# A graph network on one core: the last layer's count products for ten source blocks moved among layer 2's groups, over 352 of 391 groups

**Profile.** The page is one execution under the profiler, slowest core; times in us unless marked ns, Lnnn a source line. Parts: engine busy times, 40 slices in busy tenths (PEclk is TensorE's granted clock), DMA queues, the critical chain, the costliest instruction groups (busy, mean ns, idle before and its releaser), DMA issues. The chain is left out here.

```text
span 5125.9 us, 71950 instructions
## 1 busy us (share of the span) xinstructions
PE 3748.2 (73%) x23226; PEld 2629.8 (51%) x23241; DVE 2417.3 (47%) x6491; ACT 1982.1 (39%) x3534; POOL 3688.0 (72%) x3878
## 2 busy tenths in 40 slices
PE   6665787777678676599957666767777777677997
PEld 3364676564444443345435555555556565564443
DVE  6576997666655555334333233333333333333222
ACT  4511355556666666212114333333333343431000
POOL 6777677777777777677707777777777777775774
PEclk8855556657765767699979999999999999988998
DMA  8721233333333333488823222323333333326886
GB/s 283 295 52 36 60 108 116 105 106 109 112 117 105 121 104 119 124 295 277 278 87 83 80 80 79 83 79 83 84 83 83 82 87 82 87 80 203 281 276 193
DMA packets 485191, 666.23 MB, mean 130 GB/s; under 512 B 137277, under 2 KB 335224, under 8 KB 476643
## 3 DMA queue, kind: packets, MB, share of 16 engines
q1 hardware_dynamic: 294001, 451.54, 25.5%
q0 software_dynamic: 122848, 181.25, 14.9%
q10 hardware_dynamic: 67986, 28.96, 2.1%
HBM read 479.21 MB, written 187.16 MB: 130 GB/s over the span
## 5 line engine op out<-in xcount | busy, mean ns | idle before, releaser
L1297 POOL DMA_INDIRECT layer_msg<-snd_table,idx_src x1536 | 1456.6, 948 | 589.7 <-issue 462.9
L1297 POOL DMA_INDIRECT layer_msg<-rel_table,idx_rel x1440 | 1390.4, 966 | 467.5 <-issue 427.3
L2182 PE MATMUL layer_sum_ps<-layer_sel,layer_msg 128*128 128x128 f32 (+13 forms) x6720 | 980.8, 295 | 959.1 <-DVE layer_hidden_acc L1751 549.2
L2182 PEld LDWEIGHTS layer_sum_ps<-layer_sel,layer_msg 128*128 128x128 f32 (+2 forms) x6720 | 889.3, 210 | 1122.2 <-issue 1068.8
L1549 ACT CAST early_room<-layer_unit_ps 128x700 fp8e4<-128x700 f32 (+4 forms) x1035 | 860.8, 885 | 699.5 <-PE layer_unit_ps L2241 581.9
L2241 PE MATMUL layer_unit_ps<-layer_hot_room,layer_low_hot 128*128 128x200 bf16 (+6 forms) x4500 | 810.9, 342 | 207.0 <-ACT early_room L1549 115.2
L1739 DVE TENSOR_TENSOR layer_msg<-layer_pre_ps,layer_msg 128x512 f32<-128x512 f32 x392 | 271.2, 692 | 1272.5 <-DMA layer_msg<-snd_table,idx_src 1185.6
L2260 PE MATMUL layer_panel_ps<-layer_piece,layer_pairs 128*128 128x504 fp8e4 (+3 forms) x3136 | 699.7, 378 | 27.8 <-DMA layer_piece<-counts 27.8
L1297 POOL DMA_INDIRECT layer_msg<-h_table,idx_src x576 | 552.9, 960 | 229.1 <-issue 171.0
L2241 PEld LDWEIGHTS layer_unit_ps<-layer_hot_room,layer_low_hot 128*128 128x128 bf16 x4500 | 452.8, 135 | 482.9 <-ACT early_room L1549 326.9
L1874 DVE TENSOR_SCALAR layer_hot_room<-count_iota,frame_key 128x392 bf16<-128x392 f16 (+6 forms) x2250 | 587.2, 328 | 0.0
(11 more groups left out here) (278 smaller groups left out, 3304.7 us busy)
## 6 DMA issues: line engine op xcount, KB each, us to landing
layer_piece<-counts SPq DMA_DIRECT2D x48, 1575.0 KB
rel_table<-first_rows SPq DMA_DIRECT2D x98, 512.0 KB, 4.9
counts<-early_room SPq DMA_DIRECT2D x32, 1543.5 KB, 5.7
layer_attr<-in_edge_attr_dram SPq DMA_DIRECT2D x766, 64.0 KB
layer_piece<-counts SPq DMA_DIRECT2D x24, 1600.0 KB
layer_piece<-counts SPq DMA_DIRECT2D x18, 1562.5 KB
layer_rcv<-rcv_table SPq DMA_DIRECT2D x396, 64.0 KB, 1.9
counts<-early_room SPq DMA_DIRECT2D x16, 1568.0 KB, 5.7
```

Source lines behind the costliest of these rows:

```text
L1297: nc.gpsimd.indirect_dma_start(msg[g][:, u, 0:2 * D if dense else width], None, of, bass.IndirectOffsetOnAxis(ap=idx[:, at:at + 1], axis=0 ...
L2182: last = nc.tensor.matmul(sum_ps[g % 2][0:rows, 0:span], msg[g][:, u, 0:rows], sel[j][:, u, 0:span], start=u == 0, stop=u == TILES - 1)
```

**Old kernel.**

- median of 3 runs: 5118.44 us (5118.41 to 5123.08)
- the profiled execution: span: 5125.9 us
- its mean granted TensorE clock: 0.821 of full speed
- PE (TensorE matmul) busy: 3748.2 us, 73%
- PEld (TensorE weight load) busy: 2629.8 us, 51%
- DVE (VectorE) busy: 2417.3 us, 47%
- ACT (ScalarE) busy: 1982.1 us, 39%
- POOL (GpSimd) busy: 3688.0 us, 72%
- moved by DMA: 666.23 MB, mean 130 GB/s

**Task.**

```python
h = relu(layernorm(x))
x = x + segment_sum(einsum('ni,rio->rno', h, w_rel)[edge_type, src], dst) + b + h @ w_loop      # layer 0
x = x + concat([h, segment_sum(h[src], dst)], 1) @ W.T + b                                      # layer 1
m = relu(concat([h[src], h[dst], edge_attr], 1) @ W1 + b1) @ W2 + b2                            # layer 2
x = x + segment_sum(m, dst) / max(degree, 1) + h @ Wn + bn
m = concat([h[src], edge_attr], 1) @ W1 + b1                                                    # layer 3
x = x + concat([h, segment_sum(m, dst)], 1) @ W2 + b2
```

**Modification.**

- Layer 3 takes 352 groups by counts where it took 312, and gathers 40 groups fewer. For it, layer 0 counts 336 more tiles of edges (19 more strips of destination columns, 2352 columns from node 7880 on). Layer 1 is left at 312 groups.
- Layer 3's products for source blocks 0 to 9 are taken out of it. A block's new rows are at hand in layer 2, and there each of the 21 panels of counts is loaded for that block's 7 windows (a "unit", 7 matmuls of up to 504 columns), multiplied between two of layer 2's groups, and added to layer 3's accumulator in two VectorE additions. There are 210 units, at most one per group, over groups 115 to 371. Layer 3 streams the counts of the last 28 of 98 windows alone.
- Layer 2's sums are as wide as the span of destinations of their group (8 to 80 columns for almost all groups) where they were 128 wide.
- The panel sums of layers 1 and 3 are added to the accumulator straight from PSUM by two VectorE additions, without ScalarE's copy of the low half.
- The accumulator of layer 3 is cleared during layer 2; layer 2's normalisation uses parts of `stage` as room.

The core of the diff (`...` marks what is left out):

```diff
+TAIL_STRIPS = 4 * ((126, 4 * (((7, 1, 18),),)),) + ((112, 3 * (((7, 1, 16),),)),)
+TAIL_NODE = 7880
 DENSE_1 = 312
+DENSE_3 = 352
 DENSE_EDGES = DENSE_1 * GE
-DENSE_CH = -(-DENSE_1 // P)
+TAIL_EDGES = (DENSE_3 - DENSE_1) * GE
+DENSE_CH = -(-DENSE_3 // P)
...
-PIECES, PIECE = 4, 25
...
+DONE_BLOCKS = 10
+
+
+SEQUENCES = {1: list(range(HEAD_PANELS))[::-1], 3: list(range(len(PANELS)))[::-1]}
...
-    FIRST = DENSE_1 // PER if dense else EARLY // PER if build else 0
+    DENSE = {1: DENSE_1, 3: DENSE_3}.get(layer, 0)
+    FIRST = EARLY // PER if build else DENSE // PER
...
+    PIECES, PIECE = (4, 25) if layer == 1 else (2, 2 * KW)
+    ROW0 = 0 if layer == 1 else DONE_BLOCKS * KW
+    SEQUENCE = SEQUENCES.get(layer, [])
+    STEPS = PIECES * CUTS * len(SEQUENCE) if dense else NG
     PARTS = 11
-    PART_STEPS = (((0,), (), (1, 2, 3, 4), (), (5, 6), (7, 8), (9, 10)) if dense else
+    PART_STEPS = (((0,), (), (1, 2)) if final else
+                  ((0,), (), (1, 2, 3, 4), (), (5, 6), (7, 8), (9, 10)) if dense else
                   tuple((part,) for part in range(PARTS)))
-    SPREAD = STEPS - 2 * PIECES * CUTS if dense else STEPS
+    SPREAD = STEPS - 2 * PIECES * CUTS if layer == 1 else STEPS
...
+    unit_at, unit_list = {}, []
+    if mlp:
+        at = 0
+        for b in range(DONE_BLOCKS):
+            at = max(at, min(q for q in parts_at if parts_at[q][1] == b) + 8)
+            for n in range(len(PANELS)):
+                unit_at[at] = len(unit_list)
+                unit_list.append((b, n, at))
+                at += 1
+        assert at <= STEPS
+    UNIT_RING, PAIR_RING = 3, 3
...
+                def load_unit(u):
+                    b, n, _ = unit_list[u]
+                    cols, held, _, at = PANELS[n]
+                    of = counts[at:at + held * P * HI * cols].rearrange("(s p w) -> p s w", s=held, p=P)
+                    if u >= UNIT_RING:
+                        sp.wait_ge(unit_ready, u - UNIT_RING + 1)
+                    sp.dma_start(unit[u % UNIT_RING][:, 0:held * KW * cols].rearrange("p (s w) -> p s w", s=held),
+                                 of[:, :, b * KW * cols:(b + 1) * KW * cols]).then_inc(unit_in[u % UNIT_RING], 16)
...
+                    loads_due = list(range(len(unit_list)))
                     for q in range(NG):
                         if q % PER == 0:
                             bases = load_ordered(SP_ENGINE, q)
                         load_attr_group(q)
                         load_rcv_group(q, bases[q % PER])
+                        while loads_due and max(unit_list[loads_due[0]][2] + 2, 4) <= q:
+                            load_unit(loads_due.pop(0))
+                    for u in loads_due:
+                        load_unit(u)
...
-                        k = z // (PIECES * CUTS) - 1
-                        if z % (PIECES * CUTS) == 0 and 0 <= k < len(PANELS):
-                            cols = PANELS[SEQUENCE[k]][0] * PANELS[SEQUENCE[k]][1]
-                            act.wait_ge(piece_done, PIECES * CUTS * (k + 1))
-                            if k >= 2:
-                                act.wait_ge(combined, k - 1)
-                            nc.scalar.copy(low_sums[k % 2][:, 0:cols], panel_ps[k % 2][D:P, 0:cols]
-                                           ).then_inc(low_copied, 1)
...
+                if final:
+                    dve.sem_inc(cleared, 1)
+                else:
+                    nc.vector.memset(acc[0:sums, :], 0.0).then_inc(cleared, 1)
...
-                    sums_at = panel_sums[k % 2][:, 0:w]
                     to = acc[0:D, node:node + w]
-                    dve.wait_ge(low_copied, k + 1)
-                    dve.wait_ge(frame_added, 2 * k)
-                    nc.vector.tensor_tensor(sums_at, panel_ps[k % 2][0:D, 0:w], low_sums[k % 2][:, 0:w],
-                                            ALU.add).then_inc(combined, 1)
+                    dve.wait_ge(piece_done, PIECES * CUTS * (k + 1))
+                    if k:
+                        dve.wait_ge(frame_added, k)
+                    nc.vector.tensor_tensor(to, to, panel_ps[k % 2][D:P, 0:w], ALU.add).then_inc(panel_low, 1)
+                    dve.wait_ge(panel_low, k + 1)
+                    nc.vector.tensor_tensor(to, to, panel_ps[k % 2][0:D, 0:w], ALU.add).then_inc(combined, 1)
                     dve.wait_ge(combined, k + 1)
-                    nc.vector.tensor_tensor(sums_at.bitcast(I32), sums_at.bitcast(I32),
-                                            keep[0:D, 0:1].to_broadcast([D, w]), ALU.bitwise_and
-                                            ).then_inc(frame_added, 1)
-                    dve.wait_ge(frame_added, 2 * k + 1)
-                    nc.vector.tensor_tensor(to, to, sums_at, ALU.add).then_inc(frame_added, 1)
+                    nc.vector.tensor_tensor(to.bitcast(I32), to.bitcast(I32), keep[0:D, 0:1].to_broadcast([D, w]),
+                                            ALU.bitwise_and).then_inc(frame_added, 1)
...
+                def clear_next(part):
+                    w = ACC_W // 4
+                    nc.vector.memset(next_acc[0:D, part * w:(part + 1) * w], 0.0).then_inc(next_cleared, 1)
+
+                def add_unit(u):
+                    _, n, _ = unit_list[u]
+                    cols, held, node, _ = PANELS[n]
+                    w = cols * held
+                    to = next_acc[0:D, node:node + w]
+                    if u == 0:
+                        dve.wait_ge(next_cleared, 4)
+                    dve.wait_ge(unit_ready, u + 1)
+                    if u:
+                        dve.wait_ge(unit_added, u)
+                    nc.vector.tensor_tensor(to, to, unit_ps[D:P, 0:w], ALU.add).then_inc(unit_low, 1)
+                    dve.wait_ge(unit_low, u + 1)
+                    nc.vector.tensor_tensor(to, to, unit_ps[0:D, 0:w], ALU.add).then_inc(unit_added, 1)
...
+                        if q - 1 in unit_at:
+                            add_unit(unit_at[q - 1])
                         if q + 3 < NG:
                             select_group(q + 3)
                         if 0 < q <= NG:
-                            add_sums((q - 1) // PER, (q - 1) % PER, bases[(q - 1) % PER])
+                            add_sums((q - 1) // PER, (q - 1) % PER, bases[(q - 1) % PER], span_of(q - 1))
+                        if 20 <= q < 60 and q % 10 == 0:
+                            clear_next(q // 10 - 2)
...
+                def multiply_unit(u):
+                    b, n, _ = unit_list[u]
+                    cols, held, _, _ = PANELS[n]
+                    if n == 0:
+                        pe.wait_ge(pair_low, b + 1)
+                    if u:
+                        pe.wait_ge(unit_added, u)
+                    pe.wait_ge(unit_in[u % UNIT_RING], 16 * (u // UNIT_RING) + 16)
+                    of = unit[u % UNIT_RING][:, 0:held * KW * cols].rearrange("p (s h c) -> p s h c", s=held, h=KW)
+                    for k in range(KW):
+                        last = nc.tensor.matmul(unit_ps[:, 0:held * cols].rearrange("p (s c) -> p s c", s=held),
+                                                pair_of(b)[:, k, :, :].rearrange("p t f -> p (t f)"), of[:, :, k, :],
+                                                start=k == 0, stop=k == KW - 1)
+                    last.then_inc(unit_ready, 1)
...
+                        if q in unit_at:
+                            multiply_unit(unit_at[q])
                         if q < NG:
-                            sum_up(q // PER, q % PER)
+                            sum_up(q // PER, q % PER, span_of(q))
```

More of the change, by code:

```diff
@@ L95, in lay_out @@
 def lay_out():
-    panels, strips, frames, runs, node, tile, at = [], [], [], [], 0, 0, 0
-    for cols, shapes in PANEL_STRIPS:
+    panels, strips, frames, runs, node, tile, at, gap = [], [], [], [], 0, 0, 0, 0
+    for n, (cols, shapes) in enumerate(PANEL_STRIPS + TAIL_STRIPS):
+        if n == len(PANEL_STRIPS):
+            node, gap = TAIL_NODE, -tile % P
         panels.append((cols, len(shapes), node, at))
@@ L103, in lay_out @@
                 assert width <= WIDEST
-                if runs and runs[-1][1:3] == (width, tiles):
+                if runs and runs[-1][1:3] == (width, tiles) and n != len(PANEL_STRIPS):
                     runs[-1] = runs[-1][:3] + (runs[-1][3] + count, runs[-1][4])
                 else:
-                    runs.append((node, width, tiles, count, tile))
+                    runs.append((node, width, tiles, count, tile + gap))
                 for _ in range(count):
@@ L113, in lay_out @@
             at += P * HI * cols
-    return panels, strips, frames, runs, node, tile, at
-PANELS, STRIPS, FRAMES, RUNS, DENSE_NODES, COUNT_TILES, TABLE = lay_out()
+    return panels, strips, frames, runs, tile, at, gap
+PANELS, STRIPS, FRAMES, RUNS, COUNT_TILES, TABLE, LIST_GAP = lay_out()
+HEAD_PANELS = len(PANEL_STRIPS)
+HEAD_TILES = FRAMES[STRIPS[sum(len(shapes) for _, shapes in PANEL_STRIPS)][2]][3]
+HEAD_CH = (HEAD_TILES + LIST_GAP) // P
```

(23 more changed lines are left out.)

141 lines of the change are left out of this document (81 added, 60 removed).

**Estimate beforehand.** The prediction took layer 3 to be bound by its stream of counts, then by GpSimd's gathers, and layer 2 by gathers: 5118 - 215 + 25 + 45 + 5, about 4978 us, between 4915 and 5040 us.

**After the run.** Run time went down by 3.5%.

The changed kernel takes 4935.6 us (median of 4 runs, 4935.0 to 4949.6) where the kernel before takes 5120.8 us in the same session: a ratio of 0.9645, 95% interval 0.9633 to 0.9657, or 185 us less.

What follows compares the result with a forecast made beforehand.

Steps and rivals of the forecast that it cites:

- Layer 3 is held by its stream of counts, 350 us at 289 GB/s.: Layer 3 before: about 101 MB of counts at 289 GB/s take 350 us; after the change, 37 MB take 130 us.
- Then GpSimd sets the stage; -215 us.: Layer 3 after: static gathers fall from 366 to 163 us, saving 203 us, plus 12 us guessed: -215 us.
- The 12 us that I guessed: Layer 3: guessed saving from no longer clearing the accumulator and from most of the load of pairs going.
- about 4.5 us of 5.0 a group, it fits; +25 us.: Layer 2: TensorE's 3.4 us a group plus a 1.6 us unit, less narrower sums, fits under gathers; +25 us for disturbance.
- My 25 us for disturbance: Layer 2: TensorE catching up slowly after node parts, and loads of 93 MB disturbing the gathers, cost +25 us.
- Narrower sums give back up to 0.5 us.: Layer 2: narrower sums save TensorE up to 0.5 us a group, against 1.6 us added by a unit.
- VectorE becomes the limit between 640 and 900 us, +35 to +60 us; later there is room.: Layer 0: 336 more tiles make VectorE, already busy 226.6 of 260 us, the limit there; +45 us in the sum.
- 30 us more in 300: Layer 0, later part: TensorE, at 220 of 300 us, gains about 30 us and stays just below the gathers.
- Setup and lists: "+5 us": Setup and lists: the change adds 5 us.
- The way to the other side: TensorE limits layer 0 and layer 2's unit groups at 5.6 us a group: +320 us, about 5220 us; slower given 0.05.

**Why the prediction was right, and which of its terms missed.**

**The outcome.** The change made the kernel 185 us faster (5120.8 to 4935.6 us, ratio 0.9645); I had forecast 4978 us with 4915 to 5040 us as the range, so direction and range held, and the gain of 140 us was too small by a quarter.

**The main cause.** Layer 3, the last stage, had two limits of nearly the same length, and the change lifts both at once. Before, TensorE was busy 395 of the last 481 us, 348 us of it multiplying 98 windows of counts, while GpSimd needed 320 gathers at 1.25 us, 400 us. After, 28 windows and 160 gathers are left, and the stage fell from 480.4 to 246.6 us. Each half alone is worth little or less than nothing: with the products moved but the old counts, the kernel took 5091.1 us (30 us less than before; the stage 445.8 us, held by its gathers); with the new counts but no products moved, it took 5240.1 us (119 us more than before; the stage 547.6 us, TensorE busy 489 of it). Together they give 185 us. The 30 us of the first half are the distance between the two paths before. In seven profiles the kernel ends 36 us after the start of its last product or 16 us after that of its last gather, whichever is later; before, these were 5126 and 5093 us, 33 us apart, and the stage became 35 us shorter. Both halves keep the change's smaller edits (panel sums added straight from PSUM, the accumulator cleared earlier), which no run takes out, so their share in the 30 us is not shown apart.

**"Layer 3 is held by its stream of counts, 350 us at 289 GB/s."** The wrong engine, with a number that happened to fit. 289 GB/s was what TensorE asked for, not what the DMA engines could do. With the new counts, no products in layer 2, every second product of layer 3 left out and all loads kept, TensorE waited 137.5 us for counts, the DMA engines moved 329 GB/s (337 in the like run with eight blocks moved), and the stage shrank from 548 to 498 us. So TensorE's work was the limit and the loads stood about 10% behind it; the kernel before was not run this way, but it too waited only 13.6 us for counts. The miss showed where I relied on bytes: with eight blocks' products moved, I counted 200 us of loads against 201 us of gathers and expected 0 to 15 us; TensorE had 239.8 us of products, sums and projections, and the kernel took 48 us more than with ten blocks. For the forecast itself the slip cost little, and that was luck, since both pairs of numbers (101 MB and 1568 products, 37 MB and 588 products) gave the same 350 and 130 us. The Trainium skill, "TensorE: Matmul & The Clock Gate", section "Step-by-step: what each phase is for", says that the array takes in one column of the moving operand per cycle. By that, the 496 columns that a product has on average with the new counts (10,408 over 21 panels) take 207 ns at 2.4 GHz (an estimate from that page); the traces agree, with 443.2 us for 2058 products, 215 ns each, at a mean granted clock of 0.93 in that stage. The Trainium skill, "DMA: Bandwidth & Descriptors", section "Where 436 GB/s comes from", puts the limit of one core's traffic with HBM near 358 GB/s. The 329 and 337 GB/s reached with half of TensorE's products gone lie nearer to it than 289, but the traces do not bear it out as a ceiling: the kernel before moved 395 GB/s between 120 and 180 us, most of it stores from SBUF to DRAM.

**"Then GpSimd sets the stage; -215 us."** Right in kind: after the change 160 gathers run from 4730.8 to 4931.4 us with 2.4 us of waits for TensorE between them. The term measured -233.8 us, and its parts moved otherwise than I had them. From the first to the last gather the stage lost 201.6 us (402.2 to 200.6); I had 203, from 1.27 us a gather and 160 fewer, where the trace of before gives 1.25 us (360.5 us for 288), so 200. The 12 us that I guessed for clearing the accumulator and loading the pairs did not come: the first gather starts 29.1 us after layer 2's last one before and 30.1 us now. In their place 33 us were gained at the end of the stage, which I had left unchanged: before, TensorE's last product started at 5089.6 us, 13 us after the last gather, and the end came 49 us after that gather; now it comes 16 us after it.

**Layer 2 takes in the products: "about 4.5 us of 5.0 a group, it fits; +25 us."** It fits, and the term was too large: +5.1 us (1923.4 to 1928.5 us), of which 4.7 are gathers that took 947 instead of 944 ns in this one execution. With wide sums and all the products the layer took 1925.1 us, with no products there 1921.4 us. Between 4200 and 4500 us TensorE's busy time rose to 286 of 300 us, 4.8 us of every 5.0, and the gathers kept their rate, with GpSimd busy for 227 of 300 us. What paid for the 210 units (each the 7 products of one block with one panel) was idle time: between 3300 and 4500 us TensorE's waits for VectorE ahead of its sums fell from 344 to 43 us and VectorE's waits for gathered rows from 741 to 449 us, while GpSimd's waits for TensorE stayed at 4 us. Eight message buffers stand between GpSimd and the sums; whether fewer would have let the late groups reach it was not tried. My 25 us for disturbance were a guess against a measured 2 to 7.

**"Narrower sums give back up to 0.5 us."** Missed. With the sums 128 columns wide again the kernel took 4939.2 us, the same. In the same 300 us the matmuls are busy 62.1 us narrow and 64.1 us wide. The weight load ahead of each takes about 195 ns at either width and is a likely reason; no run changed it. Where layer 2 runs without the products (3000 to 3300 us), narrow sums even came with a mean granted clock of 0.77 and TensorE busy 248 us, where wide ones had 0.97 and 205 us: part of that stretch runs at 1.2 GHz. The Trainium skill, "TensorE: Matmul & The Clock Gate", section "Weight-path perf modes — Fast Weight Load (FWL) and DoubleRow", says that the fast weight load is off for FP32. The trace agrees: the same 128x128 weights load in 195 ns as fp32 for these sums and in 99 ns as fp16 for the products.

**Layer 0: "VectorE becomes the limit between 640 and 900 us, +35 to +60 us; later there is room."** Right in size and in the engine, and only partly in the place: +36.3 us. VectorE was busy 257 of 260 us there, but three windows of 100 us between 454 and 854 us hold 21 gathers (26 us) fewer than their counterparts before, and 17 of these 21 lie between 454 and 654 us, ahead of the stretch that I had named. In that earlier stretch VectorE was busy for 99 of 100 us in one window already in the kernel before, the window with the fewest gathers of the layer. The path is VectorE's 0/1 matrices, then TensorE's counts and sums, then a free message buffer: GpSimd's waits for TensorE over layer 0 rose from 30.5 to 57.4 us. From about 900 us on the gathers ran at nearly the old rate. TensorE's "30 us more in 300" came to 15: from 900 to 2100 us its busy time rose from 861 to 922 us. Without the added counts the same stretch of layer 0 took 1842.4 us, 41 us less.

**Setup and lists: "+5 us".** Too small: +16.2 us. 13.5 us of it go with the added counts (layer 0's first gather starts at 254.2 us with them, at 240.7 without). The first node stage ends with GpSimd's queue: its last list gather starts at 242.9 us against 229.9, and layer 0 begins 11 us later in both. Six gathers of lists and rows are added to that queue, 7.5 us at 1.25 us each; where the other 6 us come from stays open.

**The way to the other side.** I had feared 5.6 us a group in layers 0 and 2 with TensorE as the limit. It did not happen in either: after 900 us and throughout layer 2 the rate stayed at about 5.0 us a group.

**What to carry to other kernels.**

When two limits of a stage are close, follow each to the end of the kernel (here the last product plus 36 us and the last gather plus 16 us, 33 us apart), price a change of the later one alone at that gap (it brought 30 us), and look for a change that moves both. Work can be hidden in a stage that another engine paces: here TensorE went up to 95% of its time without holding the gathers, with eight message buffers in between. A stream's rate in a profile can be what was asked for: before calling it the limit, see who waits for it. Here TensorE was busy for 370 of the 407 us from its first to its last product and waited 14 us for its counts, so the stream was not what held it.

**What the runs showed of the hardware.**

- Narrower sums went with a lower granted clock. Between 3000 and 3300 us, in layer 2 and ahead of the first product there, the mean was 0.97 in the kernel before and with wide sums put back, with TensorE busy for 206 and 205 us. With narrow sums it was 0.77 in the changed kernel and 0.78 without products in layer 2, with TensorE busy for 248 and 246 us, at the same pace of the gathers.
- With narrow sums the added products went with a higher clock: between 4200 and 4500 us the mean was 0.87 without products in layer 2 and 0.98 with them (0.99 with wide sums). TensorE's five other main lines of that stretch took 228 instead of 262 us of busy time for the same groups. A part of the stretch runs at the lower of the two levels (1.2 GHz) without the products and hardly any with them. So of 103.5 us of added product time a part was paid for by the clock: the busy time rose only from 235.7 to 286.0 us. (Lines overlap, so their sum is more than the busy time of the engine.)
- In the run with the old counts, where TensorE was busy 230 of the last 446 us, the mean clock of the stage was 0.68 and one product took 163.0 us / 448 = 364 ns of busy time, where it took 215 ns in the dense stream.
- fp32 sums of 64 or 72 columns cost nearly what sums of 128 columns cost, 127 and 134 ns of busy time each (62.1 us / 488, 64.1 us / 480).
- One indirect gather of 128 rows held GpSimd for 944 ns and 0.30 us more to the next, 1.25 us in all, from each of the three tables that were gathered.
- The DMA engines moved 395 GB/s between 120 and 180 us of the kernel before (mostly stores of 512 KB from SBUF to DRAM), and 329 to 337 GB/s where counts were loaded beside gathers with half of the products left out.
